# Fused recurrent layer and quantised FFN: x's second half reloaded in pieces, down's second weight buffer moved, first zero points taken earlier

## What was changed

The 4 MB reload of x becomes 16 transfers of one column block each, issued by SyncE between the epilogue loads of down tiles 4 to 19 of pass 0; VectorE's sums of x move from tile 6 to tile 23. `wdb1` moves from `raw0` to the place of `wsum1`. With `raw0` and `raw1` free in the down stage, GpSimd's queue issues the second and third weight loads of pass 1 ahead of down's blocks 10 and 12, rather than after the down stage. VectorE takes the zero points off the first half of down's first block inside the last gate/up step (in both passes). ScalarE takes the zero point off gate/up's first weights between blocks 11 and 12 of `out_proj` rather than after it.

```diff
-    wdb = [at("wdb0", 128, FKT * 128, BF16, RAW[2]), at("wdb1", 128, FKT * 128, BF16, RAW[0])]
+    wdb = [at("wdb0", 128, FKT * 128, BF16, RAW[2]), at("wdb1", 128, FKT * 128, BF16, SUMS[1])]
...
             @blk.gpsimd
+                def ffn_weights(m):
+                    if m >= 3:
+                        e.wait_ge(p3_mm, m - 2)
+                    e.dma_start(raw[m % 3][:], wgu_h[m % NB, :, :]).then_inc(raw_in[m % 3], 16)
+
+                e.wait_ge(wo_mm, 4 * DT)
+                for m in range(2, NB):
+                    ffn_weights(m)
                 for tp in range(2):
-                    for m in range(tp * NB, (tp + 1) * NB):
-                        if m < 2:
-                            continue
-                        if m == 2:
-                            e.wait_ge(wo_mm, 4 * DT)
-                        elif m == NB:
-                            e.wait_ge(down_mm, 2 * DT - 2)
-                        elif m in (NB + 1, NB + 2):
-                            e.wait_ge(down_mm, 2 * DT)
-                        else:
-                            e.wait_ge(p3_mm, m - 2)
-                        e.dma_start(raw[m % 3][:], wgu_h[m % NB, :, :]).then_inc(raw_in[m % 3], 16)
+                    if tp:
+                        e.wait_ge(down_mm, 2 * DT - 2)
+                        for m in (NB, *range(NB + 3, 2 * NB)):
+                            ffn_weights(m)
                     for dt in range(DT):
                         d = tp * DT + dt
+
+                        if tp == 0 and dt in (10, 12):
+                            ffn_weights(NB + dt // 2 - 4)
...
             @blk.sync
                 for tp in range(2):
-                    if tp == 0:
-                        e.wait_ge(xn_out, 16)
-                        e.wait_ge(p3_mm, NB)
-                        e.dma_start(xr, xn_sp).then_inc(xr_in, 16)
...
+                        if tp == 0 and 4 <= i < 20:
+
+                            if i == 4:
+                                e.wait_ge(xn_out, 16)
+                                e.wait_ge(p3_mm, NB)
+                            a = (i - 4) * LH
+                            e.dma_start(xr[:, a:a + LH], xn_sp[:, a:a + LH]).then_inc(xr_in, 16)
...
             @blk.vector
-                def sub_wd(d):
-                    for hf in range(2):
+                def sub_wd(d, halves=(0, 1)):
+                    for hf in halves:
...
+                        if i == NB - 1:
+                            sub_wd(tp * DT, (0,))
                         result(m, 4, p4_mm, (e3_ve, m + 1), 2, 2, c21_ve, gu21)
...
-                    sub_wd(tp * DT)
+                    sub_wd(tp * DT, (1,))
...
-                        if tp == 0 and i == 6:
-                            e.wait_ge(xr_in, 16)
+                        if tp == 0 and i == 23:
+                            e.wait_ge(xr_in, 16 * KT)
                             x_sums(1)
...
             @blk.scalar
                 for dt in range(DT):
+                    if dt == DT - 4:
+                        e.wait_ge(eps_ve, 2)
+                        zero_point(0)
...
                 for tp in range(2):
-                    if tp == 0:
-                        e.wait_ge(eps_ve, 2)
-                        zero_point(0)
```

More of the change, by code:

```diff
@@ L1029, in _, with zero_point @@
                         deviation(t)
+                def zero_point(m):
+                    e.wait_ge(raw_in[m % 3], 16 * (m // 3 + 1))
+                    e.activation(raw[m % 3][:], raw[m % 3][:], AF.Identity, bias=nzero[:]).then_inc(zero_act, 1)
                 e.wait_ge(small_in, 64)
                 for dt in range(DT):
+                    if dt == DT - 4:
+                        e.wait_ge(eps_ve, 2)
+                        zero_point(0)
                     for tb in range(4):
@@ L1038, in _ @@
                                      bias=bo_sb[:, dt:dt + 1]).then_inc(wo_act, 1)
-                def zero_point(m):
-                    e.wait_ge(raw_in[m % 3], 16 * (m // 3 + 1))
-                    e.activation(raw[m % 3][:], raw[m % 3][:], AF.Identity, bias=nzero[:]).then_inc(zero_act, 1)
                 def keep(m):
```

## What the kernel has to compute

```python
xn = layernorm(x)                        # x: (8, 2048, 2048)
s = recurrent_attention(xn, Wq, Wk, Wv, Wg, bg, Wo, bo)    # 16 heads, ends in y @ Wo + bo
def qlinear(x, wq, scale):               # integer weights 0..255
    W = (wq.astype(float32) - 128.0) * scale[:, None]
    return einsum('bsd,hd->bsh', x, W)
gate = silu(qlinear(xn, wq_gate, s_gate))     # 2048 -> 5632
up = qlinear(xn, wq_up, s_up)                 # 2048 -> 5632
g = silu(qlinear(gate * up, wq_down, s_down)) # 5632 -> 2048
return x + s * g
```

## Where the time went without the edit

| | us |
|---|---|
| time, median of 3 runs | 2834.05 (lowest 2830.67) |
| profiled execution, its own time | 2827.07 |
| span of its slowest core (core 2; all cores 2813.6 to 2825.5) | 2825.5 |
| TensorE busy | 2722.2 (96%) |
| VectorE busy | 1436.3 (51%) |
| ScalarE busy | 959.4 (34%) |
| granted TensorE clock, share of full speed, 1640 to 1700 us | 0.89 |
| the same, 1700 to 1800 us | 1.00 |
| landing of one `raw` load (1024 KB, median) | 8.8 |
| landing of one half of `wdb` (704 KB, median) | 11.1 |
| landing of `xr` (4096 KB, one transfer) | 20.2 |

### One profiled run, no edit

The page is one execution under the profiler, slowest core; times in us unless marked ns, Lnnn a source line. Parts: engine busy times, 40 slices in busy tenths (PEclk is TensorE's granted clock), DMA queues, the critical chain, the costliest instruction groups (busy, mean ns, idle before and its releaser), DMA issues.

```text
span 2825.5 us, 42445 instructions; the slowest of 8 cores (2813.6 to 2825.5 us)
## 1 busy us (share of the span) xinstructions
PE 2722.2 (96%) x14704; PEld 1309.8 (46%) x14896; DVE 1436.3 (51%) x2511; ACT 959.4 (34%) x1035; POOL 323.1 (11%) x382
## 2 busy tenths in 40 slices
PE   4999999999999999999999979999999999999999
PEld 2555555555555444444444434444444444444444
DVE  2666666666665000666666643222667766642222
ACT  2555554333333112444444410001444444420000
POOL 0222222332222000000000000000000000000000
PEclk8999999999999999999999999999999999999999
DMA  7611115501113543444444468988544455558886
GB/s 153 132 58 43 58 49 104 103 22 73 55 63 48 141 112 97 78 87 90 90 90 85 85 142 155 159 156 155 107 84 85 88 90 90 90 96 159 165 157 125
DMA packets 73680, 283.91 MB, mean 100 GB/s; under 512 B 8576, under 2 KB 16896, under 8 KB 54784
## 3 DMA queue, kind: packets, MB, share of 16 engines
q0 software_dynamic: 27792, 172.04, 35.3%
q1 hardware_dynamic: 45680, 109.13, 14.5%
HBM read 409.14 MB, written 44.04 MB: 160 GB/s over the span
## 4 chain that ended last, share of the span: by engine, by line
PE 88%; DMA 5%; DVE 3%; issue 2%; ACT 1%; POOL 0%; DVEq 0%; ACTq 0%; SPq 0%; POOLq 0%
PE pb L626 37%; PE pb L659 21%; PE pb L440 18%; PE pb L566 8%; DMA wsl<-wv 2%; DMA ein_x<-xT 1%; DVE bnst L669 1%; DMA wsl<-wk 1%; PE pb L537 1%; PE pb L503 1%; PE pb L533 1%; PE pb L451 0%; PE pb L474 0%; PE pb L483 0%; DMA xb<-x 0%
## 5 line engine op out<-in xcount | busy, mean ns | idle before, releaser
L440 PE MATMUL pb<-wsl,xnT 128*128 128x512 bf16 x2959 | 689.1, 382 | 32.1 <-DMA wsl<-wq 17.2
L659 PE MATMUL pb<-gu,wdb 128*128 128x512 bf16 x2758 | 606.3, 380 | 23.7 <-DVE wdb L899 20.7
L883 DVE TENSOR_TENSOR gset<-pb,gset 128x512 f32<-128x512 f32 x616 | 422.8, 687 | 326.1 <-PE pb L626 295.9
L440 PEld LDWEIGHTS pb<-wsl,xnT 128*128 128x128 f16 x3072 | 293.2, 98 | 350.3 <-issue 37.4
L659 PEld LDWEIGHTS pb<-gu,wdb 128*128 128x128 bf16 x2816 | 275.7, 98 | 354.3 <-issue 23.6
L626 PE MATMUL pb<-xnT,wsum 128*128 128x512 f16 x1408 | 332.6, 379 | 0.0
L1042 ACT ACTIVATE raw<-raw,nzero 128x4096 f16<-128x4096 f16 x88 | 325.4, 3698 | 16.7 <-DMA raw<-wgu 16.7
L626 PE MATMUL pb<-xnT,raw 128*128 128x512 f16 x1408 | 319.7, 380 | 7.0 <-ACT raw L1042 7.0
L626 PE MATMUL pb<-xt,raw 128*128 128x512 f16 x1408 | 318.2, 379 | 0.0
L941 DVE TENSOR_TENSOR eg<-eg,ein_s 128x512 f32<-128x512 f32 x64 | 44.3, 692 | 447.5 <-ACT eg L1089 419.6
L1089 ACT ACTIVATE eg<-pb,sd_sb 128x512 f32<-128x512 f32 x64 | 43.9, 687 | 591.4 <-PE pb L659 591.4
(11 more groups left out here) (107 smaller groups left out, 2406.8 us busy)
## 6 DMA issues: line engine op xcount, KB each, us to landing
raw<-wgu POOLq DMA_DIRECT2D x88, 1024.0 KB, 8.8
wdb<-wd POOLq DMA_DIRECT2D x64, 704.0 KB, 11.1
xb<-x SPq DMA_DIRECT2D x16, 1024.0 KB, 5.0
s_sp<-sst SPq DMA_DIRECT2D x16, 1024.0 KB, 8.0
ein_s<-s_sp SPq DMA_DIRECT2D x64, 256.0 KB, 9.1
ein_x<-xT SPq DMA_DIRECT2D x64, 256.0 KB, 10.5
yT<-eg SPq DMA_DIRECT2D x64, 256.0 KB, 6.4
wsl<-wk POOLq DMA_DIRECT2D x8, 1024.0 KB, 15.5
```

The costliest lines, as they stand in the source:

```text
L440: mm = e.matmul(pb[i][:], xcols(k, c), wsl[slot][:, k * 512:(k + 1) * 512], start=(k == 0), stop=(k == KT - 1))
L659: mm = e.matmul(pb[e_slot(n) % 8][:], wdb[dt % 2][:, k * 128:(k + 1) * 128], gu[:, a:a + 512], start=(k == 0), stop=(k == FKT - 1))
L883: e.tensor_tensor(etiles(m)[new][:], prod(m, p)[:], etiles(m)[i][:], ALU.add).then_inc(signal, 1)
```

## Expected

TensorE, busy for 96% of the span, was taken to bound the kernel. Gaps of 20.7 + 4.7 = 25.4 us and perhaps 2 us for the reduced clock gave 2834 - 27 = 2807 us, range 2799 to 2822.

## Timing with the edit

New time over old: 0.9958, so close to no change.

| | before | after |
|---|---|---|
| median time, us | 2834.05 | 2820.09 |
| ratio after/before | | 0.9958, 95% interval 0.9946 to 0.9971 |
| span of the profiled core, us | 2825.5 (core 2) | 2817.6 (core 7) |
| spans of all cores, us | 2813.6 to 2825.5 | 2789.8 to 2817.6 |

What follows compares the result with a forecast made beforehand.

Steps and rivals of the forecast that it cites:

- the 14.58 us gap at down's second block: Pass 0's down: TensorE's 14.58 us wait for the second block's subtraction goes once x's reload is cut up.
- 3.06 us at the start of each pass's down: Both passes' down: TensorE's 3.06 us wait for the first block's subtraction goes, half being done in the last gate/up step.
- 4.7 us at the first gate/up step: First gate/up weights: TensorE's 4.7 us wait for the first `raw` goes, since ScalarE has room in the output projection.
- the 2.3 us at the start of pass 1: Start of pass 1: TensorE's 2.3 us wait for `raw` stays, its load waiting on the same block as before.
- a block's weights have about 6 us to spare: Pass 0's down: despite DMA engines at 0.85 and added transfers, each block's weights keep about 6 us of slack.
- strongest way to the other side: Pass 0's down: DMA engines have no room, 38 us of added transfers delay weights one for one; about 2845 us.

## Looking back

### Why the prediction was right on the old gaps and wrong on the time

**The gaps it named did close.** The prediction took three things off the time: the 14.58 us gap at down's second block, caused by the 4 MB reload of x ahead of the loads for the epilogue of the output tiles; 3.06 us at the start of each pass's down; and 4.7 us at the first gate/up step. In the changed kernel (core 7) these waits are 0.32 us, nothing and nothing, and the 2.3 us at the start of pass 1, which it let stand, went too. The four cores that have no new gap run in 2789.8 to 2792.7 us, and with the two early weight loads (of pass 1's second and third weights) put back to the end of pass 0's down stage, and all else as changed, the kernel took 2798.52 us, 1.0% under the kernel before. The forecast of 27 us fits that kernel (29 measured). For the changed kernel no term of the sum stood for a new gap; that its 2820.09 us still lie inside the stated range of 2799 to 2822 is luck.

**The step that failed is "a block's weights have about 6 us to spare".** The prediction put the cost of the pieces of x and of the two early weight loads at nothing on the ground of that slack. (It gives no working for it; the 19 us of a block less 11 for the landing and 1.7 for the subtraction make about 6.) The slack was used up, and hardly more: at the block where the new gap opened, the first half of the weights landed after 18.4 us, just as TensorE stopped, which by itself costs about 1 us. What was missed is the slack of another load. VectorE works in program order and takes the zero points off the next block's weights only behind the epilogue of a finished output tile, whose last addition needs the load `ein_x`. The load of `ein_x` in that block's way was issued at 1823.69 us, and had to land within 16.6 us for TensorE to go on at 1842.14 (from its landing to TensorE's start it took 1.8 us). In the kernel before, such loads landed in 11.5 us (median) at this place, at most 13.9; after, in 26.7, and this one in 34.2. So TensorE waited 17.6 us, nearly all of it with the first half of its weights landed and not yet prepared. It is the same chain, `ein_x`, addition, subtraction, TensorE, which the prediction had read correctly at the second block, and did not ask for again at the other blocks.

**The main cause of the lost half is the two early weight loads on top of the pieces of x.** With the early loads moved back, the gap of 17.6 us fell to 1.7 at most, and the time from a ratio of 0.9958 to 0.9898, though the 16 pieces stayed. With the pieces left out and the early loads kept, TensorE still waited 5.1 to 7.9 us in seven cores, and the ratio was 0.9923. The landing of `ein_x` around the gap, in the slowest core of each, goes the same way: 12.4 us (median) with the pieces alone, 22.7 with the early loads alone, 26.7 with both. So the early loads are what makes the gap, and the pieces raise it to as much as 17.6 us. The early loads save at most the 1.8 us that TensorE waits at the start of pass 1 without them.

**It costs through the order of VectorE's work.** With the subtraction moved to ScalarE and every transfer left as changed, `ein_x` still took 20.8 us (median), but the gap was 3.7 us, of which some 1.7 are ScalarE's slower subtraction, and the time 2801.89 us. Doing the subtraction one epilogue earlier on VectorE wasn't enough: the gap went from block 10 to block 11, 19.9 us there, and the time stayed at 2818.03.

**The sum, put right,** for the two profiled cores: 2825.5 - 20.7 (waits for down's weights) - 7.0 (waits for `raw`) + 19.1 (the new waits for down's weights) + 2.7 (the clock behind the new gap) - 1.7 (the same behind the old: 28 matmuls in 7.86 us, for 6.1) is 2817.9, and 2817.6 was measured. That it fits to 0.3 us is luck in part: TensorE's waits ahead of the FFN, which the sum leaves out, are 59.1 us in the one core and 56.2 in the other. On core 7 in both kernels the same sum, 2822.9 - 15.3 - 7.0 + 19.1 + 2.7 - 3.5, is 2818.9, 1.3 us above the measured span. The prediction's strongest way to the other side, 38 us of transfers pushing the weights late one for one, was the right place and the wrong price: the weights' own lateness cost about 1 us in the changed kernel, and about 2 with the subtraction on ScalarE.

The early weight loads go through GpSimd's queue and `ein_x` through SyncE's, and the first slow the second all the same. The Trainium skill, "DMA: Bandwidth & Descriptors", section "Issuing engines are not separate DMA queues", says that transfers begun by different engines run on the same 16 DMA engines and interleave. The trace agrees: with GpSimd's early loads moved away, SyncE's `ein_x` went from 26.7 us (median) back to 12.4.

### What to carry to other kernels

Before a transfer is moved into a stage, list what each engine does in order there, and give the slack of the last thing that the bottleneck waits for, not that of the buffer that it reads: a small epilogue load ahead of the weights' preparation sets it here. Weigh what an early load saves against what it delays: here the early loads saved at most 1.8 us at the start of the next stage, and cost up to 17.6 in the stage that they were moved into, where the DMA share already stood at 0.92. When a change closes one gap, look for the same chain at every later place where its first link can be late.

### What the runs showed of the hardware

In the changed kernel the new gap falls on one core of each pair 0-1, 2-3, 4-5, 6-7: in the profiled execution the two of a pair differ by 17 to 26 us, and in core 7 `ein_x` already took 17.2 us (median) between 1725 and 1800 us, in core 6 11.2, with the same work. In the other timed executions the spans show it again in one of each pair, not always the same one. The kernel before had the pattern on a smaller scale: there the two of a pair differ by 7 to 11 us. With the reload of x left out it is not so: seven of the eight cores waited. The Trainium skill, "HBM Reference", section "Specifications (TRN2)", says that the two cores of a pair share a memory domain's bandwidth. The pairing agrees with that; why the loads of one core of two land so much later than its neighbour's no run here shows. Neither the rate nor the DMA share tells it: from 1800 to 1850 us core 7 moved 181 GB/s at a share of 0.98, and core 6, which had no gap, 194 at 0.99.
